# Row numbers read ahead by SyncE, six turnings behind both up products, and another order on VectorE in the last shared batch

## The diff under test

SyncE reads twelve row numbers (the second halves of the four mixed blocks and blocks 4 to 11) into twelve registers after its last saves, ahead of the loop over the blocks; the others are read as before. In blocks 1, 2, 4, 7, 10 and 13 TensorE turns the activations of the block before behind both products and no longer between them. In the last shared batch VectorE's work stands in another order: the low halves come sooner, the copies of the plan later, and the sum of batch 6 last.

```diff
-            row_reg = [sp.alloc_register(f"row_reg{t}") for t in range(2)]
+            row_reg = sp.alloc_register("row_reg")
+            ahead = [(b, 1) for b in MIXED] + [(b, 0) for b in range(NX, NX + 8)]
+            ahead_reg = {s: sp.alloc_register(f"row_of{s[0]}_{s[1]}") for s in ahead}
 
             def load_rows(b, t=0):
 
                 got, n = S[f"xg_in{b % NX}"], HALF if b in MIXED else P
-                slot = slot_of(b, t)
-                sp.reg_load(row_reg[t], blk_row[slot:slot + 1, :])
+                slot, reg = slot_of(b, t), ahead_reg[b, t] if (b, t) in ahead else row_reg
+                if (b, t) not in ahead:
+                    sp.reg_load(reg, blk_row[slot:slot + 1, :])
                 if b >= NX:
                     sp.wait_ge(S["u_ps"], NP * B + whole_unit(b - NX) + 1)
-                at = sp.snap(row_reg[t], min_val=0, max_val=E * CAP + P - n)
+                at = sp.snap(reg, min_val=0, max_val=E * CAP + P - n)
...
             save(B - 2)
             save(B - 1)
+            for s in ahead:
+                slot = slot_of(*s)
+                sp.reg_load(ahead_reg[s], blk_row[slot:slot + 1, :])
             for b in range(NBLK):
...
+            def turned_late(b):
+                return b in MIXED or b in (1, 2)
...
             for b in range(NS):
                 expert_up(b, 0)
-                if b >= 1:
+                if b >= 1 and not turned_late(b):
                     turn_high(b - 1)
                 expert_up(b, 1)
+                if turned_late(b):
+                    turn_high(b - 1)
                 if b >= 2:
                     expert_down(b - 2)
...
             act_lo(j, 1)
             expert_lo(part_of_step(B, 4))
-            shared_out(B - 2)
             swiglu(n + 2, 0)
+            expert_lo(part_of_step(B, 5))
+            act_lo(j, 2)
+            swiglu(n + 3, 1, bV)
+            act_lo(j, 3)
             dve.wait_ge(S["spread_ps"], 1)
             dve.tensor_copy(bexp_c[:, 0:NBLK], bR[:, 0:NBLK]).then_inc(S["spread_out"], 1)
             dve.tensor_scalar(past[:, 0:NBLK], bR[:, NBLK:2 * NBLK], row128[:], float(BIG), ALU.is_le, ALU.mult).then_inc(S["spread_out"], 1)
-            expert_lo(part_of_step(B, 5))
-            swiglu(n + 3, 1, bV)
-            act_lo(j, 2)
-            act_lo(j, 3)
             expert_lo(part_of_step(B, 6))
+            shared_out(B - 2)
```

## What the kernel has to compute

```python
# attention part, heads of 16
phi_q, phi_k = elu(q) + 1, elu(k) + 1
context = phi_q * cumsum(phi_k * v, axis=1) * SCALE
x = x + context @ Wo.T + bo
# expert part: 8 experts, the best two of each token
logits = x @ router_w
scores = softmax(top2(logits))
for e in range(E):
    g, u = split(permuted * mask @ w1[e], 2)
    out += where(mask, (silu(g) * u) @ w2[e], 0)
combined = (unpermuted * scores).sum(axis=1)
shared = silu(x @ w_gate) * (x @ w_up) @ w_down
x = x + combined + shared
```

## Where the time went without the edit

| what | value |
| --- | --- |
| median of three runs | 350.57 us (350.32 to 350.61) |
| the profiled execution's own time | 352.41 us |
| its span | 350.8 us |
| TensorE busy | 336.1 us (96%) |
| VectorE busy | 235.2 us (67%) |
| ScalarE busy | 203.8 us (58%) |
| TensorE busy from 260 to 340 us | 80.00 us |
| low transposes of SyncE, issue to landing | 2.4 / 3.4 / 4.6 us (least, median, most) |

### One profiled run, no edit

One profiled execution on the slowest core, in us unless ns is written; L12 is line 12 of the kernel. 1 busy time (PEld: TensorE's weight loads), 2 busy tenths in 40 slices (PEclk: granted clock), 3 DMA queues, 4 the chain that ended last, 5 costly groups with the idle time before them and its releaser, 6 DMA issues.

```text
span 350.8 us, 9452 instructions
## 1 busy us (share of the span) xinstructions
PE 336.1 (96%) x3082; PEld 276.6 (79%) x3082; DVE 235.2 (67%) x584; ACT 203.8 (58%) x369; POOL 199.8 (57%) x299
## 2 busy tenths in 40 slices
PE   8999999999999999999999999999899999999991
PEld 7779878888888888988988455656468888888880
DVE  4999989899889887878788565555433344443440
ACT  2779959797887987746536354364353434443340
POOL 4776567786875868565656443453443453336443
PEclk9999999999999999999999999999999999999998
DMA  7992152564965556735774345667674176544434
GB/s 190 390 348 49 30 127 48 131 150 160 198 198 91 150 164 144 214 102 132 256 260 110 96 68 74 101 88 86 97 103 68 22 95 73 62 63 61 62 44 48
DMA packets 65774, 43.43 MB, mean 124 GB/s; under 512 B 49600, under 2 KB 60864, under 8 KB 65344
## 3 DMA queue, kind: packets, MB, share of 16 engines
q1 hardware_dynamic: 51664, 32.32, 36.0%
q0 software_dynamic: 9392, 10.44, 18.8%
q10 hardware_dynamic: 4672, 0.07, 1.0%
HBM read 19.09 MB, written 12.97 MB: 91 GB/s over the span
## 4 chain that ended last, share of the span: by engine, by line
PE 69%; DVE 14%; issue 5%; DMA 5%; ACT 3%; SPq 2%; POOL 0%; POOLq 0%; DVEq 0%
PE bU L247 13%; PE bG L247 13%; PE bU L1153 6%; PE bD L1030 5%; PE bG L1153 5%; PE bV L1218 4%; PE bQ L1218 3%; DVE ab L1694 3%; PE bQ L1174 3%; PE bV L1174 3%; PE bQ L247 2%; PE bV L247 2%; DMA xT<-rows 2%; PE bK L247 2%; DMA wd<-in_w_att 2%
## 5 line engine op out<-in xcount | busy, mean ns | idle before, releaser
L1694 DVE SCALAR_TENSOR_TENSOR ab<-bU,sg 128x512 f32<-128x512 f32 x64 | 44.2, 690 | 65.3 <-PE bU L247 32.1
L825 POOL DMA_INDIRECT out_y<-xs,dst_row x32 | 50.0, 1563 | 57.7 <-DVE dst_row L2037 28.1
L1343 ACT ACTIVATE sg<-bG 128x512 f32<-128x512 f32 x64 | 38.0, 593 | 45.4 <-PE bG L247 26.1
L598 POOL DMA_INDIRECT x_rows<-rows,slot_u x32 | 42.2, 1318 | 15.3 <-issue 14.2
L1508 ACT ACTIVATE ws_h<-ab 128x512 f16<-128x512 f32 x36 | 22.7, 629 | 47.0 <-DVE ab L1694 43.0
L2022 DVE TENSOR_TENSOR ws_h<-ab,ws_h 128x512 f16<-128x512 f32 x36 | 25.0, 694 | 20.8 <-ACT ws_h L1508 19.7
L1350 ACT ACTIVATE ah<-ab 128x512 f16<-128x512 f32 x32 | 20.1, 629 | 28.9 <-DVE ab L1694 28.8
L247 PE MATMUL bG<-work,we 128*128 128x256 f16 x240 | 29.5, 273 | 0.0
L247 PE MATMUL bU<-work,we 128*128 128x256 f16 x240 | 29.5, 273 | 0.0
L247 PEld LDWEIGHTS bG<-work,we 128*128 x240 | 23.4, 98 | 2.9 <-issue 0.2
L247 PEld LDWEIGHTS bU<-work,we 128*128 x240 | 23.4, 98 | 2.7
(11 more groups left out here) (358 smaller groups left out, 874.0 us busy)
## 6 DMA issues: line engine op xcount, KB each, us to landing
stage<-in_w_expert SPq DMA_DIRECT2D x24, 512.0 KB
we<-in_w_shared SPq DMA_DIRECT2D x3, 1024.0 KB, 11.5
out_y<-xs SPq DMA_DIRECT2D x8, 256.0 KB
xs<-bo POOLq DMA_DIRECT2D x7, 256.0 KB, 4.3
xs<-in_x SPq DMA_DIRECT2D x1, 1280.0 KB, 17.5
x_rows<-we SPq DMA_DIRECT2D x9, 134.0 KB
xs<-in_x SPq DMA_DIRECT2D x3, 256.0 KB, 4.4
work<-x_rows SPq DMA_TRANSPOSE x40
```

Of the source, the lines that this page charges most:

```text
L598: pool.indirect_dma_start(xrows, bass.IndirectOffsetOnAxis(ap=slot_u[q][:, k, t:t + 1], axis=0), rows2[q][:, t, :].bitcast(U16), None).the ...
L825: pool.indirect_dma_start(out_rows, bass.IndirectOffsetOnAxis(ap=dst_row[:, b:b + 1], axis=0), ya[b % NY], None, bounds_check=NT * P - 1, ...
L1343: act.activation(sg[q][:], src[:], ACT.Silu, scale=1.0 / WS).then_inc(S["sg_done"], 1)
L1694: dve.scalar_tensor_tensor(out=ab[q][:], in0=src[:], scalar=1.0 / WS, in1=sg[q][:], op0=ALU.mult, op1=ALU.mult).then_inc(S["a_done"], 1)
```

## On the chip

About level: a run takes 0.28% less time than it did.

The changed kernel takes 349.50 us (median of 22 runs, 348.34 to 351.33) against 350.54 us before, timed beside it (22 runs, 349.62 to 351.60): a ratio of 0.9972, 95% interval 0.9959 to 0.9985, so 1.0 us faster. The profiled execution took 349.06 us, with a span of 347.4 us.

A forecast was written before the change was run, and what follows sets the result against it. From 193 us on, TensorE's stream was taken to set the end. Four savings together 2.5 us, less about 0.5 us for the register reads, left 2.0 us: 348.5 us predicted, from 347.2 to 349.9 us.

The forecast's parts named there:

- the waits of blocks 1 and 2: In blocks 1 and 2, turning behind the second product no longer waits for ScalarE's high half: about 0.7 us off for both.
- the wait in the last mixed block: Third step of the down product waits 1.07 us for its transpose; SyncE issues it some 0.5 us sooner: 0.6 us off.
- the hold of the first down product: First low transpose goes out 1 to 2 us late and may hold the first down product for about 0.5 us.
- The wait of 0.30 us at the end of the shared batch: In the last shared batch TensorE idles for VectorE's late low half; the new order removes this: about 0.3 us off.
- In the mixed blocks 0.22 us each: Turning behind the up product saves two tile-shape changes at 0.11 us each in each of four mixed blocks: 0.9 us off.
- A read costs about 0.4 us: On SyncE, twelve register reads in front of the first low transpose take 4.5 us, at about 0.4 us each.
- The way to slower, a lone read at 0.9 us: First transpose leaves near 206 us, first down product waits over 5 us, kernel about 353 us; slower had chance 0.05.

## Review

### Why the prediction had the direction and twice the size

The forecast was 348.5 us, a gain of 2.0 us, from a sum of 2.5 us off and 0.5 us on. Measured are 349.50 us and a gain of 1.0 us (350.54 to 349.50, ratio 0.9959 to 0.9985).

**The main cause of the measured outcome.** The first down product of the expert blocks needs, for its third step, the low half of its activations, which SyncE turns by a DMA (the low transpose). The twelve register reads of SyncE send that transpose out at a time that leaves it 3.1 us, and it takes 3.42 or 4.45 us to land. The low half is ready at 197.09 us, but SyncE is busy reading until 198.90 us; the third step of the down product wants the data at 202.0 us. In one execution that step came 0.36 us late and the block lost 0.51 us, in another it came 1.39 us late and the block lost 1.8 us, against the same stretch where nothing waits. The times fall in two groups, twelve from 348.34 to 349.55 us and ten from 350.03 to 351.33, and by their sizes the wait costs about 1.1 us on average. With eight reads ahead and not twelve, and nothing else changed, the transpose goes out at 197.57 us, nothing waits, and the kernel takes 348.39 us, all runs between 348.07 and 348.57: 0.9938 of before (0.9914 to 0.9962). So the last four reads cost half of what the change could bring.

The first low transpose in one trace each ("wanted" is the start of the down product and eight matmuls of 0.109 us):

| kernel | issued, us | landed after | wanted at | blocks 0 to 3 |
| --- | --- | --- | --- | --- |
| before | 198.05 | 2.43 | 202.96 | 10.66 |
| VectorE's new order alone | 197.23 | 2.42 | 202.14 | 10.42 |
| the change, but blocks 1 and 2 turn as before | 198.89 | 2.43 | 202.02 | 10.63 |
| the whole change | 198.90 | 3.42 | 202.01 | 10.81 |
| the whole change, another execution | 198.93 | 4.45 | 202.04 | 12.10 |
| the change with eight reads | 197.57 | 2.42 | 201.82 | 10.30 |

Three terms of the forecast failed: the waits of blocks 1 and 2 (0.7 us forecast), the wait in the last mixed block (0.6 us) and the hold of the first down product (0.5 us forecast, 1.1 measured). One was too small the other way. Point by point:

- *The wait of 0.30 us at the end of the shared batch goes, 0.3 us.* Right, and undersized: the stretch up to block 0 went from 11.09 to 10.51 us, 0.58 us. The idle time of a row is counted from the modelled end of the matmul before it; from start to start a group of four takes 0.44 us there, the waiting one came 0.90 us behind its predecessor, and the one behind it took 0.11 us more as well. With VectorE's order alone the kernel took 349.84 us against 350.46.
- *Turning late in blocks 1 and 2 gives 0.7 us.* Wrong on top of VectorE's order: the forecast added up two gains that overlap. With the turnings alone blocks 0 to 3 took 9.88 us against 10.66, so 0.78 us. But with VectorE's order alone, and these turnings as before, block 1 already took 3.57 us; with eight reads and everything else changed it took 3.57 us too. It ends on GpSimd's plan, that is the rows and experts of the blocks: the small product of the plan runs at 197.73 us in the changed kernel, right behind the plan's last piece, and the register read that TensorE makes behind it, hidden before, shows as 0.38 us of "issue". Part of that is VectorE's doing, which copies the plan later; with the copies early block 1 took 3.26 us and not 3.58. Block 2 took 4.26 us with VectorE's order alone and 4.14 us with eight reads. So of the 0.7 us the traces leave 0.12 us on top of that order, and 0.36 us against the kernel before (10.66 to 10.30 us). TensorE reaches the first down product no sooner for these turnings: 201.15 us without them, 201.14 us with them.
- *In the mixed blocks 0.22 us each.* Right: 4.46 to 4.49 us became 4.23 to 4.25, 0.9 us for the four. The up product lost 0.13 us and the down product 0.11 us, the turning itself nothing. The Trainium skill says, on its page "TensorEngine Tiling (Array Packing)", section "Tiling Modes", that changing the tiling mode drains the engine; the traces agree, with two changes between half-height and full-height tiles fewer and 0.24 us less.
- *The wait of 1.07 us in the last mixed block shrinks, 0.6 us.* Wrong as a gain of the median. It was there in the one profiled execution of before, which at 352.41 us was 1.9 us above its kernel's median, and came from a transpose that took 5.32 us to land. The reads that were to shrink it brought nothing measurable alone: 350.27 us against 350.46, ratio 0.9986 to 1.0005.
- *A read costs about 0.4 us, the first transpose goes out 1 to 2 us late and holds the first down product for about 0.5 us.* Right in mechanism: 0.37 us a read on average, and 0.85 us later than before on the traces' clocks, 1.2 us counted from the same shared product. The size was that of the faster group of executions; over both groups it is about 1.1 us. The landing time was taken as 2.4 to 3.4 us, and the profile before already had one of 4.6 us; a transpose that goes out with no slack pays for the whole range. The Trainium skill gives a DMA issued by GpSimd a fixed cost of about 2 us, whatever its size, on its page "DMA: Bandwidth & Descriptors", section "Anatomy of one DMA — SWDGE (gpsimd) path"; SyncE's transposes, issued another way, come near it at their shortest, 2.4 us, while the first low one took up to 4.5 us.
- *The way to slower, a lone read at 0.9 us.* It did not come about: the slowest read took 0.70 us and the median one 0.27. But its mechanism is the one that took the other half of the gain.

Added up, 0.58 us in the shared batch, 0.36 in blocks 1 and 2 and 0.9 in the mixed blocks are 1.8 us, where the kernel with eight reads gained 2.0; less the wait of 1.1 us that leaves 0.7, where the whole change gained 1.0. The rest, 0.2 to 0.3 us, is as much as single traces differ by: blocks 0 to 3 took 10.66 us in the trace of before and 10.44 us with the reads alone.

What stays open is why the same transpose, issued at 198.90 and 198.93 us, once takes 3.42 us and once 4.45. In both executions two small DMAs of ScalarE go out from 0.09 us behind it; with these moved a block later it still took 3.1 us. With blocks 1 and 2 turned as before it went out as late and was wanted as early, landed after 2.43 us, and nine of ten times lay within 1 us; why is not shown. The turnings alone, with nothing read ahead, spread over 2.4 us as well, and their trace has a wait for a transpose of 4.06 us in block 4: the reads are not the only way to such a wait. All of the change without the reads, and eight reads with blocks 1 and 2 turned as before, were not measured. And of the median of the kernel in which only blocks 1 and 2 turn late, 351.03 us, some 0.6 us is not explained.

### What to carry to other kernels

Work moved ahead into a slack needs that slack measured after the other parts of the change, not before: here the reads had 3.67 us of free time in the old trace and 2.6 us in the new one, as the saves came later and the data sooner. Two gains that lie one behind the other can overlap: here the stretch that one of them shortened then ended on a third thing, and the second brought almost nothing. When the times of several executions fall in groups, take a second trace of the same kernel, of the other group; the place where the two differ is where to look for the cause. And before a long wait in a trace is booked as a gain, hold the profiled execution's own time against the median.

### What the runs showed that had not been expected

Parts that cost nothing or gain something alone can together make a kernel slower: with the reads, VectorE's order and the late turnings of blocks 1 and 2, but not those of the mixed blocks, it took 351.03 us, above the 350.40 us of before (ratio 1.0006 to 1.0043). And a part that brings nothing alone (the reads, 350.27 against 350.46 us) decided half of the outcome of the whole: from twelve reads to eight the median fell from 349.50 to 348.39 us. A low transpose of the same size took anything from 2.4 to 6.0 us to land in the eleven traces, and one that is late by chance shows in a different block in each: 13 in the kernel before, 7 with VectorE's order alone, 4 with the turnings alone, 2 with the whole change.
